# Mixing four paths on TensorE instead of VectorE and GpSimd, with two RMS norms folded into one factor

**Profiler page.** The page is one execution under the profiler, slowest core; times in us unless marked ns, Lnnn a source line. Parts: engine busy times, 40 slices in busy tenths (PEclk is TensorE's granted clock), DMA queues, the critical chain, the costliest instruction groups (busy, mean ns, idle before and its releaser), DMA issues. The chain is left out here.

```text
span 9411.5 us, 115845 instructions
## 1 busy us (share of the span) xinstructions
PE 7249.9 (77%) x44382; PEld 4423.5 (47%) x44382; DVE 5177.5 (55%) x9701; ACT 3394.5 (36%) x6768; POOL 1708.2 (18%) x2232
## 2 busy tenths in 40 slices
PE   6777877878778787777877778777787777887768
PEld 4445454454544445345453454534545345453454
DVE  4555555555555555545555555555555555556455
ACT  2252432524324243242433424334243342433424
POOL 2203122031220312203021020211202112021120
PEclk8887977879788787888878888788787887878878
DMA  2110111101111011110111101111011110111102
GB/s 65 21 37 11 28 41 19 37 13 28 41 21 37 11 29 40 21 39 9 33 36 23 38 9 33 36 27 33 9 33 36 28 37 5 33 36 28 41 1 37
DMA packets 333130, 268.25 MB, mean 29 GB/s; under 512 B 208769, under 2 KB 271745, under 8 KB 332473
## 3 DMA queue, kind: packets, MB, share of 16 engines
q1 hardware_dynamic: 332524, 260.15, 14.6%
HBM read 48.79 MB, written 42.02 MB: 10 GB/s over the span
## 5 line engine op out<-in xcount | busy, mean ns | idle before, releaser
L1572 DVE TENSOR_REDUCE sa_nm<-ps 128x2 f32<-128x1024 f32 (+4 forms) x1280 | 1390.0, 1114 | 342.1 <-PE ps L1553 148.3
L1651 ACT ACTIVATE sa_pt<-ps 128x512 f32<-128x512 f32 (+3 forms) x3072 | 1283.5, 492 | 803.8 <-PE ps L1640 649.4
L1636 PE MATMUL ps<-sa_qs,sa_ks 99*128 99x512 bf16 (+3 forms) x3072 | 853.1, 334 | 55.8 <-ACT sa_pt L1651 40.3
L1553 PE MATMUL ps<-sa_ks,sa_qs 96*128 96x512 bf16 (+3 forms) x2560 | 639.8, 324 | 42.4 <-DVE sa_nm L1572 29.1
L1661 PE MATMUL ps<-sa_pt,sa_va 128*17 128x512 f32 (+3 forms) x6144 | 641.8, 491 | 0.0
L651 PE MATMUL ps<-rep,stack 128*32 128x512 f32 x4608 | 539.2, 629 | 118.4 <-PEq L389 118.4
L271 POOL TENSOR_TENSOR rstd<-vare,mhalf 128x2 f32<-128x2 f32 x256 | 178.6, 698 | 2364.3 <-DVE vare L263 2364.3
L299 PE MATMUL ps<-ident,xn 128*128 128x128 f32 x1024 | 225.4, 412 | 473.1 <-PEq L318 229.0
L1636 PEld LDWEIGHTS ps<-sa_qs,sa_ks 99*128 99x128 bf16 x3072 | 290.2, 98 | 617.7 <-ACT sa_pt L1651 411.7
L1216 PE MATMUL ps<-ident,mi_part 128*128 128x128 f32 x256 | 68.6, 434 | 551.6 <-DVE mi_part L1187 551.6
L558 DVE SCALAR_TENSOR_TENSOR x<-pre,cw,x 128x1024 f32<-128x1024 f32 x288 | 367.0, 1284 | 163.2 <-ACT x L519 155.8
(11 more groups left out here) (342 smaller groups left out, 15252.0 us busy)
## 6 DMA issues: line engine op xcount, KB each, us to landing
sa_qs<-sa_parts SPq DMA_DIRECT2D x288, 128.0 KB, 4.4
sa_ks<-sa_parts SPq DMA_DIRECT2D x288, 128.0 KB, 5.7
x<-in_x SPq DMA_DIRECT2D x17, 1024.0 KB, 5.6
rep<-paths SPq DMA_DIRECT2D x64, 256.0 KB, 4.4
bounce<-paths SPq DMA_DIRECT2D x32, 512.0 KB, 2.6
out_y<-x SPq DMA_DIRECT2D x16, 1024.0 KB, 5.2
rep<-paths SPq DMA_DIRECT2D x64, 255.8 KB, 5.4
rep<-paths SPq DMA_DIRECT2D x64, 255.5 KB, 6.5
```

Of the source, the lines that this page charges most:

```text
L1553: last = nc.tensor.matmul(cols[:, i, :], qs[0:NCOMB * AD, g % NBUF, op.j + i, op.t * P:(op.t + 1) * P], ks[0:NCOMB * AD, g % NBUF, op.j + ...
L1572: nc.vector.tensor_reduce(nm[:, g % 2, op.c, op.t, op.j:op.j + op.heads], cols, AX.X, ALU.max, negate=True).then_inc(s.slot_free, 1)
L1636: last = nc.tensor.matmul(bank[:, off:], ks[0:QROWS, g % NBUF, j, kt * P:(kt + 1) * P], qs[0:QROWS, g % NBUF, j, n * BANK + off:(n + 1) * ...
L1651: nc.scalar.activation(pt[:, gs % 2, j, off:BANK], ring_bank(ring_use(gs, j))[:, off:], ACT.Exp, scale=RATIO).then_inc(s.ring_out, 1)
```

**Old kernel.**

- time, median of 3 runs: 9440.59 us (9407.96 to 9462.72)
- profiled execution, its time and its span: 9413.3 us, 9411.5 us
- PE (TensorE matmul) busy: 7249.9 us (77%), x44382
- PEld (TensorE weight load) busy: 4423.5 us (47%), x44382
- DVE (VectorE) busy: 5177.5 us (55%), x9701
- ACT (ScalarE) busy: 3394.5 us (36%), x6768
- POOL (GpSimd) busy: 1708.2 us (18%), x2232
- mean granted TensorE clock: 0.818
- mixing stage, first sequence: first mixing instruction to first add to the residual: 310.83 to 350.12 us

**Task.**

```python
p = jax.nn.softmax(logits, -1)
p = p * (1.0 - 4.0 * FLOOR) + FLOOR
mixed = sum((p[..., i:i + 1] * outs[i] for i in range(4)))
rms = jnp.sqrt(jnp.mean(mixed * mixed, -1, keepdims=True) + EPS_MIX)
mixed = mixed / rms * mix_w
rms2 = jnp.sqrt(jnp.mean(mixed * mixed, -1, keepdims=True) + EPS_NORM)
o_n = mixed / rms2 * onorm_w
return o_n.reshape(B, L, H * dh) @ Wo
...
x = x + _L0_attn_a_ref(_layernorm(x, axis=-1), ...)
```

**Change tried.** The paths are weighted in place by VectorE alone. TensorE turns and sums them in one go: each 128x128 tile of a weighted path is the stationary operand, the identity is the moving one, and the four paths accumulate in the same PSUM tile, which then holds the mix channel-major. Both norms become one factor: the square of the product of both roots is the sum over the head of m² (w² + EPS) / 64, plus EPS², for a mix m and `mix_w` w, so one sum of squares is enough, with a constant per channel (`mixc`, made once at setup) inside the square. ScalarE squares from PSUM and keeps a copy `mT`; TensorE sums the squares over a head by matmuls with `ones2`; GpSimd takes the power of -0.5; ScalarE widens the factor to 64 channels; TensorE turns it by matmuls with the identity; VectorE multiplies `mT` by it out of PSUM; TensorE projects. `mix_w` is folded into `Wo` at setup. In the diff, most of the removed lines are cut: they are those of `mix_and_project` above.

```diff
...
+                pool.wait_ge(s.const, 2)
+                pool.wait_ge(s.mix_square, 1)
+                nc.gpsimd.tensor_tensor(mixv[:, 1, :], mixv[:, 0, :], k.mhalf[:, 0:HALVES], ALU.pow).then_inc(s.mix_square, 1)
...
-                    nc.vector.tensor_scalar(k.wo[:, a, :], wo_raw[:, a, :], onorm[:, 0:1], None,
-                                            ALU.mult).then_inc(s.prepared, 1)
+                    nc.vector.tensor_scalar(k.wo[:, a, :], wo_raw[:, a, :], onorm[:, 0:1], mixw[:, a:a + 1],
+                                            ALU.mult, ALU.mult).then_inc(s.prepared, 1)
+                settle(nc.vector.tensor_tensor(mixv[:, 0, :], mixw[:], mixw[:], ALU.mult))
+                nc.vector.tensor_scalar(mixv[:, 0, :], mixv[:, 0, :], EPS, 1.0 / DH, ALU.add, ALU.mult).then_inc(s.mix_square, 1)
+                dve.wait_ge(s.mix_square, 2)
+                nc.vector.tensor_tensor(k.mixc[:], mixv[:, 0, :], mixv[:, 1, :], ALU.mult).then_inc(s.prepared, 1)
...
-        part = [sb(f"mi_part{i}", [P, T, D]) for i in range(PATHS)]
-        sq = sb("mi_sq", [P, T, D])
+        mT = sb("mi_mt", [P, HALVES, L])
+        sqT = sb("mi_sqt", [P, HALVES, L])
         oT = sb("mi_ot", [P, HALVES, L])
-        ms = sb("mi_ms", [P, 4, T * H])
+        ms = sb("mi_ms", [P, T * H])
+        scale = sb("mi_scale", [P, T * H])
+        wide = sb("mi_wide", [P, T, D])
         paths = [m.local_tm, m.mid_tm, m.delta_tm, m.v_tm]
...
+        def half(n):
+            return slice(n * BANK, (n + 1) * BANK)
...
+                    cols = slice(n * GN, (n + 1) * GN)
                     pool.wait_ge(s.scale_in, n + 1)
+                    nc.gpsimd.tensor_tensor(scale[:, cols], ms[:, cols], k.mhalf[:, 0:GN], ALU.pow).then_inc(s.scale, 1)
                 inverse_deviations(nc, k, s, pool)
...
                 for n in range(NB):
...
+                    for i in range(PATHS):
+                        nc.vector.tensor_tensor(of(paths[i], n), of(paths[i], n),
+                                                m.prob[:, n * GN:(n + 1) * GN, i:i + 1].to_broadcast([P, GN, DH]),
+                                                ALU.mult).then_inc(s.part, 1)
+                for n in range(NB):
+                    dve.wait_ge(s.summed, n + 1)
+                    nc.vector.tensor_scalar(ms[:, n * GN:(n + 1) * GN], ps[:, SUMS + n, 0:GN], EPS * EPS, None,
+                                            ALU.add).then_inc(s.scale_in, 1)
+                for n in range(NB):
+                    for a in range(HALVES):
+                        dve.wait_ge(s.spread, HALVES * n + a + 1)
+                        nc.vector.tensor_tensor(oT[:, a, half(n)], mT[:, a, half(n)], ps[:, HALVES * n + a, :],
+                                                ALU.mult).then_inc(s.ot, 1)
                 add_with_statistics(nc, k, s, dve, settle, lambda u: ps[:, 4 + u, :])
 
             @block.scalar
             def _(act):
                 for n in range(NB):
...
+                    for a in range(HALVES):
+                        act.wait_ge(s.mixed, HALVES * n + a + 1)
+                        nc.scalar.activation(sqT[:, a, half(n)], ps[:, HALVES * n + a, :], ACT.Square,
+                                             scale=k.mixc[:, a:a + 1]).then_inc(s.square, 1)
+                    for a in range(HALVES):
+                        nc.scalar.activation(mT[:, a, half(n)], ps[:, HALVES * n + a, :], ACT.Copy).then_inc(s.kept, 1)
                 for n in range(NB):
...
+                    act.wait_ge(s.scale, n + 1)
+                    nc.scalar.activation(of(wide, n), bc(scale[:, n * GN:(n + 1) * GN], DH), ACT.Copy).then_inc(s.wide, 1)
                 normalise(nc, k, s, act, k.x1)
 
             @block.tensor
             def _(pe):
...
+                def mix(n, some):
+                    for i in some:
+                        pe.wait_ge(s.part, PATHS * n + i + 1)
+                        for a in range(HALVES):
+                            for j in range(TN):
+                                last = nc.tensor.matmul(ps[:, HALVES * n + a, j * P:(j + 1) * P],
+                                                        paths[i][:, n * TN + j, a * P:(a + 1) * P], k.ident[:],
+                                                        start=(i == 0 and j == 0), stop=(i == PATHS - 1),
+                                                        skip_group_check=True)
+                            if i == PATHS - 1:
+                                last.then_inc(s.mixed, 1)
+                def sum_squares(n):
                     for a in range(HALVES):
...
+                        pe.wait_ge(s.square, HALVES * n + a + 1)
+                        for j in range(TN):
+                            t = n * TN + j
+                            last = nc.tensor.matmul(ps[:, SUMS + n, j * H + 2 * a:j * H + 2 * a + 2],
+                                                    sqT[:, a, t * P:(t + 1) * P], k.ones2[:],
+                                                    start=(a == 0 and j == 0), stop=True, skip_group_check=True)
+                    last.then_inc(s.summed, 1)
+                def spread_scale(n):
+                    pe.wait_ge(s.wide, n + 1)
+                    pe.wait_ge(s.kept, HALVES * (n + 1))
                     for a in range(HALVES):
...
+                        for j in range(TN):
+                            last = nc.tensor.matmul(ps[:, HALVES * n + a, j * P:(j + 1) * P],
+                                                    wide[:, n * TN + j, a * P:(a + 1) * P], k.ident[:],
+                                                    start=(j == 0), stop=True, skip_group_check=True)
+                        last.then_inc(s.spread, 1)
+                def project(n):
+                    pe.wait_ge(s.ot, HALVES * (n + 1))
+                    for t in range(n * TN, (n + 1) * TN):
+                        for a in range(HALVES):
+                            last = nc.tensor.matmul(ps[:, 4 + t // 2, (t % 2) * D:(t % 2 + 1) * D], oT[:, a, t * P:(t + 1) * P],
+                                                    k.wo[:, a, :], start=(t % 2 == 0 and a == 0), stop=(a == HALVES - 1),
+                                                    skip_group_check=True)
+                        if t % 2:
+                            last.then_inc(s.out, 1)
+                mix(0, range(PATHS))
+                mix(1, range(2))
+                sum_squares(0)
+                mix(1, range(2, PATHS))
+                sum_squares(1)
+                spread_scale(0)
+                spread_scale(1)
+                project(0)
+                project(1)
     clear(nc, s)
```

More of the change, by code:

```diff
@@ L107, in setup @@
         onorm = sb("su_onorm", [P, 1])
+        mixw = sb("su_mixw", [P, HALVES])
+        mixv = sb("su_mixv", [P, 2, HALVES])
         tau = sb("su_tau", [P, 3])
@@ L136, in _ @@
                     (wo_raw, w["Wo"].rearrange("(k p) n -> p k n", p=P)),
-                    (onorm, w["onorm"]), (k.mixw, w["mixw"]),
+                    (onorm, w["onorm"]), (mixw, w["mixw"].rearrange("(k p) -> p k", p=P)),
                     (k.rw1[:, 0:2, :], w["rw1"][0:D].rearrange("(k p) n -> p k n", p=P)),
@@ L1112, in sb @@
             return tmp.enter_context(nc.sbuf_tensor(name, shape, F32))
-        part = [sb(f"mi_part{i}", [P, T, D]) for i in range(PATHS)]
-        sq = sb("mi_sq", [P, T, D])
+        mT = sb("mi_mt", [P, HALVES, L])
+        sqT = sb("mi_sqt", [P, HALVES, L])
         oT = sb("mi_ot", [P, HALVES, L])
-        ms = sb("mi_ms", [P, 4, T * H])
+        ms = sb("mi_ms", [P, T * H])
+        scale = sb("mi_scale", [P, T * H])
+        wide = sb("mi_wide", [P, T, D])
         paths = [m.local_tm, m.mid_tm, m.delta_tm, m.v_tm]
         TN, GN = T // NB, T * H // NB
+        SUMS = 6
         def of(ap, n):
             return ap[:, n * TN:(n + 1) * TN, :].rearrange("p t (h d) -> p (t h) d", h=H)
[L1125 to L1131, removed]
+        def half(n):
+            return slice(n * BANK, (n + 1) * BANK)
         with nc.Block() as block:
@@ L1135, in _ @@
                 for n in range(NB):
[L1136 to L1142, removed]
+                    cols = slice(n * GN, (n + 1) * GN)
                     pool.wait_ge(s.scale_in, n + 1)
-                    cols = slice(n * GN, (n + 1) * GN)
-                    nc.gpsimd.tensor_tensor(ms[:, 3, cols], ms[:, 2, cols], k.mhalf[:, 0:GN], ALU.pow).then_inc(s.scale, 1)
+                    nc.gpsimd.tensor_tensor(scale[:, cols], ms[:, cols], k.mhalf[:, 0:GN], ALU.pow).then_inc(s.scale, 1)
                 inverse_deviations(nc, k, s, pool)
@@ L1150, in _ @@
                 settle = chain_of(dve, s.dve)
[L1152 to L1189, removed]
@@ L1190, in _ @@
-                for n in range(NB):
-                    dve.wait_ge(s.turned, HALVES * n + 2)
-                    nc.vector.tensor_copy(oT[:, 1, n * BANK:(n + 1) * BANK], ps[:, HALVES * n + 1, :]).then_inc(s.ot1, 1)
+                for n in range(NB):
```

(25 more changed lines are left out.)

**Predicted.** The stage's serial chain, which all other stages wait for, was taken as the bound: first add 5.6 us earlier, 90 us over 16 sequences, discounted to about 3.8 us each, 60 us in all, giving 9380 us, range 9310 to 9475.

**After the run.** The edit saved 1.4% of the run time.

| | before | after |
|---|---|---|
| time, median | 9446.31 us of 4 runs (9407.96 to 9462.72) | 9303.26 us of 4 runs (9291.3 to 9323.21) |
| profiled execution, time and span | 9413.3 and 9411.5 us | 9299.12 and 9297.2 us |
| mean granted TensorE clock | 0.818 | 0.842 |

The ratio is 0.9856, with a 95% interval of 0.9821 to 0.9892: the kernel is 1.4% faster, 143 us between the medians. The forecast was 9380 us, with 9310 to 9475 as its range.

The account below looks back on a forecast made before the run.

Parts of the forecast that it names:

- That the stage is serial, and its gain counts 16 times: Mixing and projection stage: other stages wait for its 39.3 us from first product to first add; losses come off 16 times.
- The rise of the clock: TensorE in the mixing: clock rises about 8.5 us after it resumes, so 19 slow matmuls at about 0.45 us.
- the sum at full clock: First product to first add: the steps, with the projection at full clock, put the first add near 344.5, 5.6 us earlier.
- The price of a matmul: Mixing on TensorE: 64 matmuls of 128x128 at 0.24 us each at full clock, from four in a 0.98 us row.
- The discount for a second fall of the clock: Power and widening: gaps over 1 us may drop the clock, projection then 0.9 us a matmul; gain counted 3.8, not 5.6 us.
- The rival path: Mixing: clock stays down, 64 matmuls take 29 us instead of 19.4, first add 5 to 8 us later, about 9550 us; slower 0.16.
- The removed work: Mixing: five of VectorE's eight passes over a half go (3.0 us beside GpSimd, 1.22 without), two products and a second norm.
- The norms: Behind the mixing: a second norm listed as removed; new chain's squares 1.3 us, sums 1, power 2.9, widening 1.1.

**Why the prediction was right in direction and under half the size.**

**The main cause.** The stage is a serial chain that all engines wait for, and the change shortens it from 39.17 to 30.05 us in each of 16 sequences, 146 us; 11.5 us go back once in the setup. Most of it does not come from TensorE's summing. With the old token-major order kept, but GpSimd out of the mixing and one norm in place of two, the chain took 32.11 us, so 7.06 of the 9.12 us (77%); in the time of the kernel that run gained 74 of 143 us, with some 40 us lost in other stages (see "Still open"). The two parts add up nearly: GpSimd's two products moved to VectorE gave 2.37 us alone, one factor alone 4.41 us. The rest, 2.06 us, lies in the channel-major chain and TensorE's clock. The changed kernel with its sums put back on VectorE took 31.51 us, and with matmuls that compute nothing added to it 29.72 us. So the clock ahead of the turning back is worth 1.8 us, the channel-major order about 0.6 us at the lower clock, and that TensorE adds in place of VectorE brings nothing in the stage (it is 0.3 us later than the run with fillers). In the time of the kernel the run with fillers stays 18 us behind the change; in its profiled execution the stage was no longer, but the delta-rule stage, which no edit touches, took 36 us longer than in the change.

**That the stage is serial, and its gain counts 16 times: right.** 16 times 9.12 us less the setup's 11.5 us is 134 us, against 143 us measured, whose interval (1.1% to 1.8%) reaches from 102 to 169 us. That the two lie so close is in part chance. The two profiled executions differ by 114 us: 146 less 11.5 for the setup, less 28 for a longer delta-rule stage, and some 8 us gained elsewhere.

**The rise of the clock: the term that was mis-sized most.** The prediction let TensorE run slowly for about 8.5 us after it resumed, read from the old projection, and so put the end of the mixing at 22.7 us after the first product. Fed without a gap, TensorE had its full clock 3.9 to 6.2 us after its first matmul, and the mix was done after 19.5 us in the first sequence and at the latest after 20.6. The old 8.5 us had been taken where transposes came in bursts with idle time between them. The end of the mixing accounts for some 3 us of the 3.6 us by which the sum at full clock (33.7 us) was too long. About 2 of them are the earlier rise (8.6 us of slow matmuls were counted, at 0.45 us each instead of 0.24, and 3.9 to 6.2 us measured), the rest small sizes: in the steady stretch the matmuls followed each other at 0.22 us, and the sums took 1.8 us instead of 2. The price of a matmul was close, 0.24 us forecast for 128 columns at full clock, but it had been read from a row of matmuls with 32 moving columns; that 128 cost the same was assumed, and the change showed it.

**The discount for a second fall of the clock: the fall came, at another place and cheaper.** The prediction took off 1.8 of 5.6 us a sequence, without a sum for it, in case the clock fell during the power and widening and the projection ran slowly. It does fall, in all 16 sequences, 22 to 25 us after the first product. But it falls on the turning back of the factor, which takes 5.52 us in the first sequence, and in 15 of 16 sequences it is up again before the projection begins; four projection matmuls took 1.93 us, against 3.66 before. In the one sequence where it rose only at 31.4 us, the first add came at 32.78 us, 3 us late: what the discount supposed everywhere. The two terms, the late rise and this discount, are together the 5.3 us a sequence by which the prediction put the gain too low. The rival path, a clock that stays down through the mixing for 9550 us, did not occur in any sequence.

**The removed work: miscounted.** The prediction spoke of five of VectorE's eight passes over a half removed. VectorE made five passes a half and GpSimd two; now VectorE makes four. The slip did not enter the sum. What it hid did matter: the old ten passes of VectorE took 21.0 us because half of them ran beside GpSimd at 2.8 to 3.4 us instead of 1.22. Fourteen passes by VectorE alone take 16.7 us. The prediction had both prices, 3.0 us beside GpSimd and 1.22 without, and drew nothing from them on the old chain.

The Trainium skill, page "SBUF — State Buffer", section "SBUF: two separate sides", says that VectorE and GpSimd share a pair of ports under an exclusive lock, which a VectorE instruction with two SBUF inputs takes against a GpSimd one that reads SBUF. The trace agrees: a sum with two inputs took 2.84 us beside GpSimd and 1.22 us without.

**The norms: not priced.** The sum walked the new chain and never compared the old one between the end of the mixing and the projection, 14.6 us, with its successor, 8.1 us. There lies the largest part of the difference: two squares, two reductions and two sets of small operations in a row, of which one set is left. This did not bend the sum, which set the whole new chain against the measured old one; it left the prediction without the place where most of the gain lay.

**The setup: overlooked.** The prediction counted nothing outside the stage. A power placed ahead of a 10.33 us memset in GpSimd's program moved the memset out from under the loading, and VectorE's cast beside it took 10.45 us instead of 0.42.

**Still open.** The runs on the sums by VectorE, with and without fillers, and the token-major run gained 74 to 112 us, some 30 to 40 us less than 16 times their gain in the stage with the setup taken off. Stages that the edits don't touch took that much longer in their traces, for the most part the delta-rule stage; this was seen and not tested. The run with one factor alone fell short by 36 us in the same way, beside its known costs. Why the first stage of the loop is 1.4 us longer in that run and in the token-major one was not found.

**What to carry to other kernels.**

When a change moves work to another engine and merges steps as well, price the two parts of the old chain against the new one separately; here merging two norms and taking a helping engine away gave three quarters of the stage's gain, and the engine that got the headline work gave almost nothing by its adding. A pass given to GpSimd is only free if VectorE's passes beside it keep their time: compare the minimum and the maximum of the same line before splitting work between the two. TensorE's clock in a tail depends on what TensorE does before it: here matmuls that compute nothing, placed in the waits of a chain of 31.5 us, brought it to 29.7. In the kernel before, 112 of them at the head of the stage brought nothing (39.00 us against 39.17): they ended 3 us ahead of the tail, and the clock fell.

**What the runs showed of the hardware.**

Instructions that did not change took different times as TensorE's clock fell at other places. The delta-rule stage by windows, two sequences of the kernel before and then two of the kernel after; the instructions are the same:

```profile
2526.10:2618.70 92.60, 79.64 (x636) 75.08 (x636) 56.23 (x126) 20.99 (x66) 36.31 (x51) 0.82 0.00 1
1939.10:2036.70 97.60, 84.22 (x636) 79.30 (x636) 56.51 (x126) 20.98 (x66) 35.99 (x51) 0.77 0.00 1
```

```profile
1343.10:1435.80 92.70, 79.73 (x636) 75.15 (x636) 56.41 (x126) 20.95 (x66) 36.45 (x51) 0.82 0.01 1
1916.60:2014.30 97.70, 84.36 (x636) 79.38 (x636) 56.69 (x126) 20.95 (x66) 36.06 (x51) 0.77 0.00 1
```

A mean clock of 0.77 instead of 0.82 costs 5 us in this stage. In the profiled execution of the kernel before, each of the last twelve sequences had the short form; after the change nine of sixteen have a long one of 97 us or more, and over all sixteen the stage takes 28 us longer. The likely reading, not tested, is that a shorter stage shifts all that follows against the changes of the clock, so that differences of some 30 us between two kernels here can come from that alone; the kernel before itself spread from 9397 to 9463 us. The Trainium skill, page "TensorE: Matmul & The Clock Gate", section "What's actually happening", says that the point of the rise depends on where the first matmul falls against a count that runs on freely. The traces agree that it moves: the same program got its clock 3.9 us after its first matmul in one sequence and 6.2 us after it in another. That is a wider spread than the 0.5 us either way that the section gives, and the measurement decides.

The clock fell 22 to 25 us after the first product although TensorE had been idle only 0.86 us; before that it had run 16 weight loads with matmuls of 2 columns, 1.95 us. GpSimd's power of -0.5 took 0.70 us for 128x2 elements, 2.90 us for 128x16 and 10.5 us for 128x64, so about 0.16 us for each element of a partition and 0.4 us besides: it belongs on the small side of a reduction.
